# Batch 0 prepared in another order: loads by need, keys by groups of four heads, Wq split on GpSimd

### What is the reference?

```python
q = rmsnorm((layernorm(x) @ Wq).reshape(B, Sq, H, D), gq)
k = rmsnorm((ctx @ Wk).reshape(B, Skv, H, D), gk)
v = (ctx @ Wv).reshape(B, Skv, H, D)
attn = softmax(einsum('bqhd,bkhd->bhqk', q, k) / sqrt(D))
x = x + tanh(g_xattn) * (einsum('bhqk,bkhd->bqhd', attn, v).reshape(B, Sq, H * D) @ Wo)
x = x + tanh(g_ffn) * ffn(layernorm(x))   # a shared expert and one of 8 routed experts for each token
```

### What does the change do?

- The loads are issued in another order: Wk, ctx of batch 0, the tokens of batch 0, the small vectors, the first half of Wq, Wv, Wo, the second half of Wq, the other tokens.
- For batch 0 only the key blocks of the first four heads (13 of 52) are computed ahead of the periods; the other 39 lie in slots of the periods -3 to 2. Their norms are taken in two parts: heads 0 to 3, then heads 4 to 15.
- Wv's transposes come after that shorter lead, the products of Wv and Wo in the periods -3 and -2, and the low half of ctx after period -1 on GpSimd.
- Wq is cast and split on GpSimd in two halves; before, ScalarE cast it.
- The statistics of the layer norm are taken for one batch at a time: VectorE in period 8 of the batch before, their roots on GpSimd in period 9. Before, VectorE did all 16 token tiles ahead of the periods.
- The zeros for the sorted tokens are one transfer after the first two broadcasts; before, 23 transfers ahead of all of them.
- In the periods, a ctx transpose now stands at the head of its slot, and VectorE's query means stand ahead of the last slot but one.

The core of the diff:

```diff
-    DVE_STEPS = "T0 O D T1 {0} M0 L E T2 {1} F A T3 {2} M1 {3} {4}"
+    DVE_STEPS = "T0 O D T1 {0} M0 L E T2 {1} F A T3 {2} M1 W {3} {4}"
-    for c, h in ((1, 4), (2, 8), (3, 11)):
-        RING[h][1] += f" C{c}"
+    for c, h, slot in ((1, 4, 2), (2, 8, 1), (3, 11, 2)):
+        RING[h][slot] = f"C{c} " + RING[h][slot]
-    NORM_AT, LOAD_AT, STORE_AT = 10, 13, 14
+    STATS_AT, ROOTS_AT, NORM_AT, LOAD_AT, STORE_AT = 8, 9, 10, 13, 14
+    EARLY_KEYS = [(-3, 0, 2), (-3, 1, 4), (-3, 2, 3), (-2, 1, 4), (-2, 2, 3), (-2, 3, 3), (-1, 1, 4), (-1, 2, 3), (-1, 3, 3),
+                  (0, 0, 3), (0, 1, 2), (0, 2, 3), (0, 3, 2)]
+    SECOND_KEYS = ["", "", "K0 K1", "K2 K3", ""]
+    EARLY_ROWS = [(-2, 0), (2, 1)]
+    FIRST_HEADS = 4
+    lead = []
+    for t in range(NKT):
+        if t % 4 == 0:
+            lead.append((0, "C", t // 4))
+        lead.append((0, "K", t, 0))
+    lead.append((0, "X", 0))
+    rest = [(0, "K", t, i) for i in range(1, 4) for t in range(NKT)]
...
@@ SyncE
             for k in range(2):
                 sp.dma_start(stage_wk[k], Wk[:, k * 1024:(k + 1) * 1024]).then_inc(ld["wk"], 16)
+            load_ctx(0)
+            sp.dma_start(x_all[:, 0:QT, :], tokens[:, 0:QT, :]).then_inc(ld["x"], 16)
...
-            sp.dma_start(x_all[:, :, :], x.rearrange("b (t p) m -> p (b t) m", p=P)).then_inc(ld["x"], 16)
+            load_wq(0)
             for k in range(2):
                 sp.dma_start(stage_wv[k], Wv[:, k * 1024:(k + 1) * 1024]).then_inc(ld["wv"], 16)
...
-            load_ctx(0)
-            for k in range(KT):
-                for s in range(2):
-                    n = 2 * k + s
-                    buf = (stage_wk + stage_wv)[n]
-                    if n == 0:
-                        sp.wait_ge(wk_t, 4)
-                        sp.wait_ge(w_split, 2)
-                        sp.wait_ge(wv_t, 4)
-                    sp.dma_start(buf, Wq[k * P:(k + 1) * P, s * 1024:(s + 1) * 1024]).then_inc(ld["wq"], 16)
+            load_wq(1)
+            sp.dma_start(x_all[:, QT:NT, :], tokens[:, QT:NT, :]).then_inc(ld["x"], 16)
+            def first_rk():
+                for u in EARLY:
+                    if (u.b, u.kind, u.what[0]) == (0, "R", 0):
+                        sp.wait_ge(k_free[u.bank], u.free + 1)
+                sp.dma_start(rk_dram[0:FIRST_HEADS, :], rkt[0:FIRST_HEADS, :]).then_inc(rk_stored, 16)
+                sp.wait_ge(rk_stored, 16)
+                sp.wait_ge(w_split, 6)
+                for h in range(2):
+                    load_rk(0, h)
+                sp.wait_ge(c_done, CONSTS)
+                sp.dma_start(xs_dram.rearrange("(n p) m -> p n m", p=P),
+                             zeros.rearrange("p (a m) -> p a m", a=1).broadcast_to([P, NS, DM])).then_inc(f_zero, 16)
+                sp.wait_ge(w_split, 8)
...
@@ GpSimd
+            def split_wq(s):
+                pool.wait_ge(ld[f"wq{s}"], 32)
+                cols = slice(s * 1024, (s + 1) * 1024)
+                for k in range(KT):
+                    pool.tensor_copy(wq_hi[:, k, cols], stage_wq[s][k]).then_inc(wq_cast, 1)
+                    pool.wait_ge(wq_cast, KT * s + k + 1)
+                    pool.tensor_tensor(wq_lo[:, k, cols], stage_wq[s][k], wq_hi[:, k, cols], ALU.subtract).then_inc(w_split, 1)
...
+            def token_roots(b):
+                pool.wait_ge(ln_v, b * 1 + 1)
+                pool.sem_inc(paced_pool, 1)
+                chain = Chain(pool, ln_root, b * ROOT_STEPS, carrier=paced_pool)
+                v, y, t = (lnx[:, parity(b), i, :] for i in range(3))
+                root(pool, chain, v, y, t, y).then_inc(ln_ready, 1)
...
+            token_roots(0)
+            split_wq(0)
+            key_norms(0, 0)
             periods(pool.Fori(0, B // 2 - 1), period)
...
@@ TensorE (in one period)
+                    elif kind == "Z":
+                        ring(EARLY[i])
...
+                if is_batch(b, -1) and h < H - 1:
+                    value_out_weights(*((0, 4) if h == H - 3 else (4, 8)))
...
@@ VectorE
+            def tokens_stats(b):
+                par = parity(b)
+                for t in range(QT):
+                    dve.bn_stats(xstats[:, par, t, :], x_all[:, ds(b * QT + t, 1), :]).then_inc(x_stats, 1)
+                for t in range(QT):
+                    dve.wait_ge(x_stats, b * QT + (t + 1))
+                    dve.sem_inc(paced_dve, 1)
+                    dve.bn_aggr(xmv[:, par, t, :], xstats[:, par, t, :]).then_inc(x_aggr, 1)
```

More of the change, by code:

```diff
@@ L19 @@
+import collections
 from contextlib import ExitStack
@@ L122, in flamingo_layer @@
     NU = len(USES)
+    FIRST_HEADS = 4
[6 more added lines that the diff above has]
+    rest = [(0, "K", t, i) for i in range(1, 4) for t in range(NKT)]
+    norms = [[(0, "R", part, i) for i in range(4)] for part in range(2)]
+    EARLY_SLOTS = {n: [[] for _ in range(5)] for n in range(-3, 3)}
+    for n, slot, count in EARLY_KEYS:
+        EARLY_SLOTS[n][slot] += [rest.pop(0) for _ in range(count)]
+    assert not rest
+    EARLY_SLOTS[EARLY_ROWS[0][0]][EARLY_ROWS[0][1]] += norms[0]
+    EARLY_SLOTS[EARLY_ROWS[1][0]][EARLY_ROWS[1][1]] += norms[1]
+    for n in range(3):
+        for slot in range(5):
+            for step in (SECOND_KEYS if n == 1 else RING[n])[slot].split():
+                kind, i = step[0], int(step[1:])
+                EARLY_SLOTS[n][slot].append((1, "C", i) if kind == "C" else (1, "K", n - 1, i))
+    EARLY = []
+    for use in lead + [use for n in EARLY_SLOTS for slot in EARLY_SLOTS[n] for use in slot]:
+        b, kind = use[:2]
+        bank_of = 1 - EARLY[-1].bank if EARLY and b == 0 else use[-1] % 2
+        EARLY.append(Use(kind, b, use[2:], len(EARLY) + 1, bank_of, 1 + sum(u.bank == bank_of for u in EARLY),
+                         sum(u.kind == "K" for u in EARLY)))
+    FROM_FIRST = [sum(u.b == 0 and u.bank == p for u in EARLY) - len(BANK_USES[p]) for p in range(2)]
+    LEAD = len(lead)
     KROWS = [P] * FT + [LAST]
@@ L295, in flamingo_layer @@
         block = top.enter_context(nc.Block())
[L298 to L301, removed]
+        stage_wk = [SP[0][t][:, 0:1024] for t in range(QT)]
+        stage_wv = [SP[1][t][:, 0:1024] for t in range(QT)]
+        stage_wo = [a[:, 1024:3072] for a in half]
+        stage_wq = [[RK[k][:, 0:1024] for k in range(KT)], [a[:, 0:1024] for a in half]]
+        wvt = [SP[0][t][:, 0:1024] for t in range(QT)]
+        T_BANKS, VO_BANKS = [bank[0], bank[1], bank[2], bank[6]], [bank[7], bank[0], bank[1], bank[2], bank[6]]
         four = lambda h: slice((h % 8) * P, (h % 8 + 4) * P)
@@ L356, in filled, with use_of, ctx_use, square_of @@
         def filled(steps, b, h):
-            return steps.format(*(RING[h] if prepares(b + 1) else [""] * 5)).split()
[L360 to L366, removed]
+            if type(b) is int and b * H + h < 3:
+                slots, first = [], LEAD
+                for n in range(-3, 3):
+                    for slot in EARLY_SLOTS[n]:
+                        if n == b * H + h:
+                            slots.append(" ".join(f"Z{first + k}" for k in range(len(slot))))
+                        first += len(slot)
+                return steps.format(*slots).split()
+            return steps.format(*(RING[h] if prepares(b + 1) else [""] * 5)).split()
+        def use_of(b, kind, h, i):
+            t = key_tile(kind, h) if kind in "KJ" else None
+            kind = "K" if kind == "J" else kind
+            what = (t, i) if kind == "K" else (1, i) if kind == "R" else (i,)
+            early = [u for u in EARLY if is_batch(b, u.b) and (u.kind, u.what) == (kind, what)]
+            if early:
+                return early[0]
+            place = (("J" if t == FT else kind) if kind == "K" else kind, h, i)
+            return Use(kind, b, what, b * NU + (FROM_FIRST[0] + FROM_FIRST[1]
+                                                + USES.index(place) + 1), i % 2,
+                       b * len(BANK_USES[i % 2]) + (FROM_FIRST[i % 2] + BANK_USES[i % 2].index(place) + 1),
+                       b * (NKT * 4) + (t * 4 + i) if kind == "K" else None)
+        CTX_USED = [(0, 0), (4, 1), (8, 2), (11, 3)]
+        def ctx_use(b, c):
+            return use_of(b, "C", CTX_USED[c][0], c)
         def key_tile(kind, h):
             return FT if kind == "J" else h - 1
+        def square_of(u):
+            return u.sums % 2 if type(u.b) is int else u.what[1] % 2
+        def rows_of(u):
+            if not is_batch(u.b, 0):
+                return slice(0, H)
+            return slice(0, FIRST_HEADS) if u.what[0] == 0 else slice(FIRST_HEADS, H)
         def score_pair(j):
@@ L446, in store_rk @@
             def store_rk(b):
[L447 to L450, removed]
+                for i in (2, 3):
+                    u = use_of(b, "R", 14, i)
+                    sp.wait_ge(k_free[u.bank], u.free + 1)
+                    sp.sem_inc(paced_sp, 1)
                 if not is_batch(b, 0):
@@ L521, in _ @@
```

(172 more changed lines are left out.)

177 lines of the change are left out of this document (79 added, 98 removed).

### What does the profiler show before the change?

How to read it: one execution, slowest core, us unless ns; L and a number is a source line. 1 busy time by engine, 2 the same in 40 slices (tenths; PEclk the granted TensorE clock), 3 DMA queues, 4 the chain that set the end, 5 groups by cost and what they waited for, 6 DMA issues and landing times.

```text
span 2066.6 us, 45559 instructions
## 1 busy us (share of the span) xinstructions
PE 1879.3 (91%) x13333; PEld 1300.8 (63%) x13333; DVE 1482.3 (72%) x3278; ACT 1356.8 (66%) x1968; POOL 988.0 (48%) x1450
## 2 busy tenths in 40 slices
PE   3869999999999999989999999999999988778996
PEld 2236667666766676666666776666676666555663
DVE  3747887888778878877788777877888777754333
ACT  3647777777777777767777776777777666433331
POOL 2036655565546554645464645654556466513002
PEclk7979999999999999999999999999999999889998
DMA  7059999998999899999999999989998999965112
GB/s 237 1 120 222 228 190 220 213 229 189 222 199 226 186 229 198 224 189 208 194 231 204 193 219 201 219 192 213 229 222 164 232 229 257 213 168 240 52 49 87
DMA packets 929934, 399.73 MB, mean 193 GB/s; under 512 B 875264, under 2 KB 903056, under 8 KB 928528
## 3 DMA queue, kind: packets, MB, share of 16 engines
q1 hardware_dynamic: 919504, 364.18, 83.9%
q0 software_dynamic: 10176, 32.51, 5.6%
HBM read 153.30 MB, written 25.20 MB: 86 GB/s over the span
## 4 chain that ended last, share of the span: by engine, by line
PE 74%; issue 6%; SPq 6%; DVE 5%; POOL 4%; ACT 2%; DMA 2%; POOLq 0%; DVEq 0%; ACTq 0%
PE bank L306 16%; PE bank L307 15%; PE bank L308 15%; PE score_banks L306 8%; PE score_banks L308 8%; PE score_banks L307 8%; SPq L444 3%; POOL pq_lo L584 2%; PE bank L773 2%; SPq L438 2%; DMA rk_bcast<-keys_inverse_norms 1%; DVE sp L1282 1%; ACT pq_hi L1056 1%; PE bank L721 1%; DMA pt_lo<-in_L_xattn_Wo_dram 1%
## 5 line engine op out<-in xcount | busy, mean ns | idle before, releaser
L1282 DVE CUSTOM_DVE_ANT_0 sp<-score_banks,rk_bcast 128x802 f32<-128x802 f32 (+1 forms) x512 | 507.5, 991 | 276.3 <-PE score_banks L308 251.1
L584 POOL TENSOR_TENSOR pq_lo<-sp,pq_hi 128x1601 f16<-128x1601 f32 x128 | 415.1, 3243 | 561.2 <-ACT pq_hi L1056 561.1
L306 PE MATMUL bank<-pt_hi,ctx_hi 128*128 128x256 f16 (+1 forms) x1664 | 457.1, 275 | 31.7 <-issue 31.7
L307 PE MATMUL bank<-pt_lo,ctx_hi 128*128 128x256 f16 (+1 forms) x1664 | 456.5, 274 | 0.0
L308 PE MATMUL bank<-pt_hi,ctx_lo 128*128 128x256 f16 (+1 forms) x1664 | 456.2, 274 | 0.0
L1049 ACT ACTIVATE sp<-sp,nbias,rq 128x1601 f32<-128x1601 f32 x256 | 439.7, 1718 | 19.9 <-DVE nbias L1292 17.9
L1056 ACT ACTIVATE pq_hi<-sp 128x1601 f16<-128x1601 f32 x256 | 393.4, 1537 | 85.3 <-DMA pt_lo<-pq_lo 83.9
L1005 ACT ACTIVATE k_sq<-bank 128x512 f32<-128x512 f32 (+1 forms) x416 | 248.2, 597 | 275.1 <-PE bank L308 265.4
L306 PE MATMUL score_banks<-ctxt_hi,qp_hi 128*128 128x401 f16 (+1 forms) x1024 | 345.1, 337 | 34.3 <-DVE mx L1282 27.9
L307 PE MATMUL score_banks<-ctxt_lo,qp_hi 128*128 128x401 f16 (+1 forms) x1024 | 343.9, 336 | 0.0
L308 PE MATMUL score_banks<-ctxt_hi,qp_lo 128*128 128x401 f16 (+1 forms) x1024 | 343.7, 336 | 0.0
(11 more groups left out here) (253 smaller groups left out, 3148.4 us busy)
## 6 DMA issues: line engine op xcount, KB each, us to landing
rk_bcast<-keys_inverse_norms SPq DMA_DIRECT2D x128, 800.5 KB, 5.5
split_weights<-w POOLq DMA_DIRECT2D x54, 256.0 KB, 5.4
w<-split_weights SPq DMA_DIRECT2D x8, 1536.0 KB, 17.0
w_f<-_L_ffn_gate_up_proj_dram POOLq DMA_DIRECT2D x32, 256.0 KB, 5.8
ctx_f<-in_ctx_dram SPq DMA_DIRECT2D x8, 768.0 KB
pt_hi<-pq_hi SPq DMA_TRANSPOSE x256, 5.7
pt_lo<-pq_lo SPq DMA_TRANSPOSE x256, 5.1
w_f<-in_L_ffn_down_proj_dram POOLq DMA_DIRECT2D x16, 256.0 KB, 6.0
```

What stands on the lines that cost most here:

```text
L306: pe.matmul(ps, lhs[0], rhs[0], start=start, stop=False)
L307: pe.matmul(ps, lhs[0], rhs[1], start=False, stop=False)
L584: pool.tensor_tensor(pq_lo[0][:, 0:KV], SP[u][0][:, :], pq_hi[0][:, 0:KV], ALU.subtract).then_inc(s_lo0, 1)
L1282: dve.tensor_tensor_reduce(two(SP[u][q]), ps, two(RK[u]), 1.0, NEG, ALU.mult, ALU.max, mx2[:, q, j % 2:j % 2 + 1]).then_inc(s_scd, 1)
```

### How fast was the old version?

| what | before |
|---|---|
| median of 3 runs | 2062.77 us (2061.24 to 2077.33) |
| the profiled execution's own time | 2068.14 us |
| its span in the trace | 2066.6 us |
| PE busy | 1879.3 us (91%) |
| DVE busy | 1482.3 us (72%) |
| ACT busy | 1356.8 us (66%) |
| POOL busy | 988.0 us (48%) |
| moved by DMA | 399.73 MB |

### Faster or slower?

New time over old: 0.9863, so faster.

| | before | changed |
|---|---|---|
| median | 2063.15 us (4 runs, 2061.24 to 2077.33) | 2035.52 us (4 runs, 2024.92 to 2050.04) |
| ratio to before, 95% interval | | 0.9863 [0.9828, 0.9899] |
| the profiled execution's own time | 2068.14 us | 2035.38 us |
| its span in the trace | 2066.6 us | 2033.8 us |

A forecast was written before the change was run, and what follows sets the result against it. TensorE was taken as the bound in the steady heads (busy 49.13 of 50.00 us), with the gain ahead of them. Terms: 36 + 29 - 12 - 13 = 40 us, less 1 to 2; predicted 2022 us, range 2000 to 2044.

The forecast's parts named there:

- The first transpose of ctx at about 12 us instead of 47.84: Start of batch 0's preparation: ctx loaded second, Wo, Wv and Wq steps moved behind its first transpose; 36 us won.
- A lead (from there to the transposes of the tokens) of about 20 us: First ctx transpose to token transposes: 13 key blocks, some 0.8 us each, instead of 52, same four ctx groups; 29 us won.
- From the tokens to the first scores about 40 us instead of 28.33: Token transposes to first scores: 19 moved key blocks, Wv transposes and value products added, partly overlapped; about 12 us lost.
- That the scores, once there, are used: Start of the heads: scores start near 72 us instead of 124.94; no separate term for their use by VectorE.
- The last 20 key blocks: Periods already carrying scores: each block costs VectorE 0.686 us, 13.7 us together, mostly paid; 13 us lost in the sum.
- 1 to 2 us for the statistics and roots of all batches: Per-batch layer norm work in the periods: rides in GpSimd's and VectorE's slack, costing 1 to 2 us.
- the rival: GpSimd's per-batch root chain delays low halves some 7 us in seven batches: 49 us, about 2073 us; no separate chance given.

### Why the prediction came out right, and which step of it was off

The kernel became 27.6 us faster (ratio 0.9863, interval 0.9828 to 0.9899) because the preparation of batch 0, almost serial before, now starts earlier and partly overlaps the first periods: VectorE begins the scores of head 3 at 137.53 us instead of 160.82, 23.3 us earlier, and what follows that hardly changes. I had forecast 2022 us, 41 us faster, in a range of 2000 to 2044. The sum itself gave only 38 to 39 us (40 less 1 to 2).

In the terms of that sum: TensorE begins the scores 49.2 us earlier (the forecast had 53), of which a wait that the sum left out takes 13.6 us and the last key blocks with the rest of the first heads 12.3 us (the forecast had 13). That leaves the 23.3 us. The measured time lies inside the forecast range because that was wide enough for the missing term.

**The first transpose of ctx at about 12 us instead of 47.84: right.** It comes at 9.92 us. The early transfer is needed for that: with ctx issued behind Wo again the transpose came at 24.64 us, head 3 15.4 us later, and the kernel took 2055.16 us.

**A lead (from there to the transposes of the tokens) of about 20 us with 13 key blocks instead of 48.77 us with 52: nearly right.** It lasts 24.2 us (9.92 to 34.16). With all 52 blocks put back into it, it lasted 56.0 us, which makes 0.81 us for each block moved, as I had assumed; head 3 came 10.0 us later and the kernel took 2052.33 us. What I missed is a wait: in the lead TensorE stands for 8.2 us waiting for VectorE's low half of ctx, against 3.7 us before. So the gain rests on both parts: without the early ctx 7.9 us of it are left at head 3, without the moved key blocks 13.3 us.

**From the tokens to the first scores about 40 us instead of 28.33, with 19 moved key blocks in it: right in size, by luck in part.** It takes 41.6 us (34.16 to 75.77). But TensorE makes 29 blocks there, not 19: those of period -1 lie ahead of the first scores too. They are cheaper than I had assumed: with these blocks back in the lead, the stretch from the tokens to the end of the split of ctx was only 11.6 us shorter, 0.4 us for each block, because they fill time in which TensorE is otherwise idle (11.6 of 35.3 us without them, 4.6 of 46.9 us with them).

**That the scores, once there, are used: this step failed.** The sum went from the first scores on TensorE straight to the end and left out SyncE's queue. VectorE multiplies the scores by the broadcast inverse norms, and it waited for these for 14.4 us, until 91.68 us. So it began 15.9 us after TensorE, against 2.3 us before the change (127.27 against 124.94): 13.6 us are lost. SyncE stood for 63.0 us at the wait that guards the load of ctx of batch 1, because the change had moved the low half of ctx of batch 0 to the end of period -1, and the store and the broadcast lay behind that wait. The kernel before has the wait too, 57.9 us long, but there the norms came later still, and it cost nothing.

With that load moved behind the broadcasts head 0 began at 74.92 us and head 3 at 124.97 us; with the split of ctx done earlier instead, at 77.22 and 124.75 us. Against the two traces of the changed kernel (137.53 and 132.87 us) the wait costs 8 to 13 us at head 3. With all key blocks ahead of the periods, moving that load behind the broadcasts gained 8.2 us at head 3. The price in the whole time is less certain: 10.2 us with the early split (2033.35 against 2043.59 us on one chip, intervals of the ratios just overlapping), 9.3 us with all key blocks ahead (2043.04 against 2052.33 us), but only 5.7 us with the load moved in the changed kernel (2029.81 against 2035.52 us, intervals overlapping). The forecast has 13.4 us too much: at the start the wait accounts for all of it, in the whole time for 6 to 10 us.

**The last 20 key blocks, in periods that already carry scores, for about 13 us: right in size, by luck.** From head 0 to head 3 it takes 45.85 us instead of 33.55, 12.3 us more. VectorE sums only the ten blocks of period 0 there; TensorE had made the ten of period -1 before the first scores. With all blocks ahead of the periods the stretch took 36.0 us, so the ten cost 9.8 us, about 1 us each and not the 0.686 us of VectorE's part, and 2.5 us are something else. Half the blocks, each dearer, gave the right total.

**1 to 2 us for the statistics and roots of all batches, and the rival, that GpSimd's root chain delays its low halves by 7 us in each of seven batches: the rival did not come.** In the changed kernel's first trace the seven chains did take 5.4 to 5.5 us each, close to the 7 feared, but the heads did not get longer by it. All seven lie in the heads 3 to 116, and these take 1487.6 and 1504.6 us in the two traces of the changed kernel, against 1501.8 us before. Over the whole kernel, too, the gain of the median is close to the gain at head 3 in every kernel run, in us:

| kernel | gain of the median | gain at head 3 |
|---|---|---|
| changed, first and second time | 27.6 and 24.4 | 23.3 and 28.0 |
| with ctx of batch 1 loaded behind the broadcasts | 32.6 | 35.9 |
| with ctx of batch 0 split early | 34.7 | 36.1 |
| with all key blocks ahead of the periods | 10.1 | 13.3 |
| with all key blocks ahead and ctx of batch 1 loaded behind the broadcasts | 19.4 | 21.5 |
| with ctx of batch 0 issued behind Wo | 7.2 | 7.9 |

The two differ by at most 4.3 us, less than the 4.7 us by which the two traces of the changed kernel differ at head 3. So what lies behind head 3 costs nothing that stands out of the spread, and nothing like 49 us; whether the statistics cost the forecast 1 to 2 us, the runs can't tell. The other parts of the change (the split of Wq on GpSimd, the statistics by batch, the single transfer of zeros, the order of the steps within a period) were not tried alone, nor was the order of the engines' work without the order of the loads.

### What carries over to other kernels?

When a step is moved later, look through every queue that runs in order for a wait on that step: here one wait of SyncE, harmless before the change (57.9 us long), kept SyncE for 63.0 us after it and held back a small store and a broadcast that had nothing to do with it. How long a wait lasts does not tell what it costs; what is ready and stands behind it does. Count the start of a kernel to the moment when the second operand of the first consumer is there, not to the moment when the first is. Work is cheapest in the periods in which the bounding engine waits for something else: 29 key blocks cost 11.6 us in the periods -3 to -1 and 23.5 us in the lead.

### What did the runs show of the hardware?

- A store of four rows of 1601 numbers took 2.10 us from its issue to the broadcast that waited for it (53.28 to 55.38 us) when it was issued alone, and 4.15 us (82.50 to 86.65 us) when it was issued 1.2 us behind the load of ctx, 768 KB. The seven traces since the change agree: 2.1 us in the two in which it was issued ahead of that load, 4.15 to 4.33 us in the other five. That the large transfer ahead of it makes the difference is likely; through what was not tried.
- After the 12.38 us in which TensorE stood still, its score matmuls started 0.33 us apart instead of the 0.17 us of before the gap, until 94.38 us; from 98.01 us on they started 0.17 us apart again. The mean granted clock was 1.00 of full speed from 75 to 80 us and 0.67 from 92 to 100 us: the engine came back at the lower of its two levels (1.2 and 2.4 GHz).
- Single runs of the changed kernel spread by more than parts of the change are worth: 2035.20 to 2058.76 us in six runs on one chip. Its two traces took 2035.38 and 2058.76 us, and the difference lies all along: the slower one is 4.7 us ahead at head 3, but takes 9.5 us longer from head 3 to 52, 7.5 us longer from 52 to 116 and 8.0 us longer from 116 to 127. Why was not found.
